# A language-model block on one core: two selection passes per dense chunk in place of four, TensorE's order chosen by array form, and four dense heads in some tiles

## What was changed

- Selection: the sources of a pair of dense heads are laid out in groups of 64 rows, three bf16 parts of the score and the ranks for 16 entries, so that one transposed block carries everything that four chunks need. A chunk then takes two matmuls (score, rank) in place of four, and a pair's transposes are 64 matmuls of 64 output rows in place of 8 of 128. They go through eight PSUM banks and eight ScalarE copies in place of two. The table's rows are permuted to suit when the merged table is written at the start, by four transfers in place of one for each table half.
- Dense heads: tiles 0 to 2 of each sequence have four (pairs 2 and 3), all others two. Each pair is one run of 32 chunks. This makes 38 runs and 1216 chunks in place of 32 and 1024, and 2880 gathers in place of 3072.
- Order: the scheduler adds 0.3 to the place of a TensorE step whose array form (64 rows, 64 columns, or full) differs from the step before, and charges 0.09 us for the change. Places and buffers change too: attention 1 up to three tiles ahead in place of two, attention 2 at 1.6 in place of 1.8, nine in place of ten tiles of h1, three buffers for transposed sources.

```diff
-    ND = 2
+    FEW = 3
+    dense = lambda u: (2, 3) if u % T < FEW else (3,)
-    RH = 10
+    RH = 9
-    LATER = 1.8
+    LATER = 1.6
-    FIRST = -4.0
+    FIRST = -30.0
+    ALIKE = 0.3
+    SWITCH = 0.09
+    FORM = dict(s="rows", qp="rows", q2="rows", pv="columns", re="columns", da="columns")
-    front_at = lambda u: u - 2.0
+    front_at = lambda u: u - min(FRONT, LEAST_FRONT + RAMP * u) if u else FIRST
...
-            for entry in sorted(able[engine]):
+            first = lambda entry: (entry[0] + (ALIKE if engine == "PE" and FORM.get(entry[2][1]) != form.get(engine) else 0), entry[1])
+            for entry in sorted(able[engine], key=first):
...
+                    if engine == "PE":
+                        length += SWITCH if FORM.get(name[1]) != form.get(engine) else 0
+                        form[engine] = FORM.get(name[1])
...
+            dst = kv_table[rows, at * D:(at + 1) * D].rearrange("(a b c) f -> a b c f", a=4, b=NKEYS)
+            src = (keys_table, values_table)[which][rows, :].rearrange("(b a c) f -> a b c f", b=NKEYS, a=4)
+            for a in range(4):
+                act.dma_start(dst[a], src[a]).then_inc(s_table, 16)
...
 # TensorE, da: transposes of the sources
-                        for k in range(n * AT_ONCE, min(4, (n + 1) * AT_ONCE)):
-                            for d in range(ND):
-                                at = k % AT_ONCE * W + d * P
-                                last = nc.tensor.matmul(dst[:, at:at + P], ranks[:, d, :] if k == 0 else below3[:, k - 1, d * P:(d + 1) * P],
-                                                        ident_bf[:], start=True, stop=True)
+                        for k in range(AT_ONCE):
+                            for e in range(2):
+                                at = k * W + e * P
+                                for side, group in enumerate((n // 2, 4 + n % 2 * 2 + k)):
+                                    last = nc.tensor.matmul(dst[side * D:(side + 1) * D, at:at + P], src_parts[:, slot["src", u, pair], e, group, :],
+                                                            ident_bf[:], start=True, stop=True)
...
 # TensorE, db: the selection
-                        for part in range(1, 4):
-                            nc.tensor.matmul(dst[:, 0:W], sel[:, c, :], dT[:, part, :], start=part == 1, stop=part == 3)
-                        nc.tensor.matmul(dst[:, W:2 * W], sel[:, c, :], dT[:, 0, :], start=True, stop=True).then_inc(s_x, 1)
+                        parts = dT[:, slot["dT", u, pair, c // 4], c // 2 % 2 * W:(c // 2 % 2 + 1) * W]
+                        nc.tensor.matmul(dst[:, 0:W], sel[:, 0, c % 2, :], parts, start=True, stop=True)
+                        nc.tensor.matmul(dst[:, W:2 * W], sel[:, 1, c % 2, :], parts, start=True, stop=True).then_inc(s_x, 1)
...
 # VectorE, db: the cutoff
-                        V.scalar_tensor_tensor(e, X[slot["db", u, c]][:, W:2 * W], 0.0, e, ALU.max, ALU.min).then_inc(s_xv, 1)
+                        V.scalar_tensor_tensor(e, X[slot["db", u, pair, c]][:, W:2 * W], float(TOPK), e, ALU.is_lt, ALU.mult).then_inc(s_xv, 1)
```

More of the change, by code:

```diff
@@ L67, in lm_block @@
     GROUPS = U // GT
-    ND = 2
-    NG = H - ND
+    FEW = 3
+    dense = lambda u: (2, 3) if u % T < FEW else (3,)
+    NG = H - 2
+    ng = lambda u: 2 * dense(u)[0]
+    heads_of = [(u, h) for u in range(U) for h in range(ng(u))]
+    nth = {head: n for n, head in enumerate(heads_of)}
+    first_half = lambda u, h: 2 * nth[u, h]
+    runs = [(u, pair) for u in range(U) for pair in dense(u)]
+    MOST = max(2 * len(dense(u)) for u in range(U))
+    run = {key: n for n, key in enumerate(runs)}
     CHUNKS = HROWS // P
     HALF = TOPK // 2
-    W = ND * P
+    W = 2 * P
+    AT_ONCE = BANK // W
+    DA = CHUNKS // (2 * AT_ONCE)
+    ROW_SPAN = HROWS // 4
+    SRC = 3
+    FRONT = 3.0
+    RULES_AT = 3.0
+    LEAST_FRONT = 3.0
+    RAMP = 0.3
+    KEPT = 16
+    NDT = 3
     SLOTS = 4
@@ L121, in lm_block @@
             src = ("ACT", "rx", u // GT) if att == 1 else ("ACT", "q1", u)
-            step(("PE", "qp", att, u), 0.91, place, [src],
+            step(("PE", "qp", att, u), 0.99, place, [src],
                  [("X", ("qp", att, u)), (f"Q{att}", ("q", att, u))] + ([("H1", ("h1", u))] if att == 1 else []),
@@ L141, in lm_block @@
                         takes += [("SS", ("ss", *g), 2 * chunks(u)), ("LEAST", ("least", *g))]
-                    step(("PE", "s", *g, c), 0.03 + 0.267 * n, place, needs, takes,
+                    step(("PE", "s", *g, c), 0.12 + 0.213 * n, place, needs, takes,
                          [("q", att, u)] if p == LAST and c == chunks(u) - 1 else [])
@@ L192, in lm_block @@
             needs = [("DVE", "c", u, n - 1)] if n else [("ACT", "q2", u, 0), ("ACT", "q2", u, 1)]
-            if n == 3 and ND and u:
-                needs.append(("DVE", "du", u - 1))
+            if n == 3 and u:
+                needs.append(("DVE", "du", u - 1, LAST))
             step(("DVE", "c", u, n), length, at + 0.02 + 0.01 * n, needs)
@@ L198, in lm_block @@
         step(("DVE", "wn", u), 0.95, at + 0.36, [("ACT", "we", u)])
[L199 to L203, removed]
-            for d in range(ND):
[L205 to L211, removed]
-            for c in range(CHUNKS):
[L213 to L230, removed]
@@ L232, in lm_block @@
-        for h in range(NG):
+        for h in range(ng(u)):
+            step(("DVE", "row", u, h), 2.2, at + 0.31 + 0.05 * h, [("DVE", "row", u, h - 1) if h else ("DVE", "c", u, end)])
+        step(("DVE", "count", u), 0.5 + 0.55 * (H - ng(u)), at + 0.5, [("DVE", "row", u, ng(u) - 1)])
+        last = ("DVE", "count", u)
+        for pair in dense(u):
+            m = run[u, pair]
+            step(("DVE", "du", u, pair), 1.5, at + 0.6, [last], [("SRC", ("src", u, pair))])
+            last = ("DVE", "du", u, pair)
+            for h in (2 * pair, 2 * pair + 1):
+                step(("DVE", "rank", u, h), 4.6, at + 0.6 + 0.05 * (h - ng(u)), [last], [], [("pks", u)] if h == H - 1 else [])
+                last = ("DVE", "rank", u, h)
+            share = (pair - dense(u)[0]) / len(dense(u))
+            for c in range(CHUNKS):
+                place = u + 0.05 + 0.9 * (share + c / CHUNKS / len(dense(u)))
+                if c % 4 == 0:
+                    n = c // 4
+                    step(("PE", "da", u, pair, n), 0.22, place - 0.05, [("PE", "da", u, pair, n - 1) if n else last],
+                         [("X", ("da", u, pair, n)), ("DT", ("dT", u, pair, n))], [("src", u, pair)] if n == DA - 1 else [])
+                    step(("ACT", "da", u, pair, n), 0.5, place - 0.05, [("PE", "da", u, pair, n)], [], [("da", u, pair, n)])
+                load = ("SP", "tab", u, pair, c)
+                n = m * CHUNKS + c - TAB_SLOTS
+                step(load, 0.1, place - 0.2, [("PE", "dc", *runs[n // CHUNKS], n % CHUNKS) if n >= 0 else ("ACT", "table", 2 * H - 1)], [("TAB", ("tab", u, pair, c))], [], 4.0)
+                needs = [("PE", "db", u, pair, c - 1)] if c else []
+                if c % 4 == 0:
+                    needs.append(("ACT", "da", u, pair, c // 4))
+                step(("PE", "db", u, pair, c), 0.22, place, needs,
+                     [("X", ("db", u, pair, c)), ("E", ("e", u, pair, c))] + ([("ACC", ("acc", u, pair))] if c == 0 else []),
+                     [("dT", u, pair, c // 4)] if c % 4 == 3 else [])
+                step(("ACT", "db", u, pair, c), 0.3, place, [("PE", "db", u, pair, c)])
+                step(("DVE", "db", u, pair, c), 0.37, place, [("ACT", "db", u, pair, c)], [], [("db", u, pair, c)])
+                step(("PE", "dc", u, pair, c), 0.46, place, [("DVE", "db", u, pair, c), load] + ([("PE", "dc", u, pair, c - 1)] if c else []),
+                     [], [("e", u, pair, c), ("tab", u, pair, c)])
+            needs = [("PE", "dc", u, pair, CHUNKS - 1), ("DVE", "wn", u)]
+            if m:
+                needs.append(("ACT", "k", *runs[m - 1]))
+            if u >= KEPT:
+                needs.append(("PE", "pv", 2, T - 1, pair, halves(T - 1) - 1))
+            step(("ACT", "dd", u, pair), 0.6, u + 1.0, needs, [], [("acc", u, pair)])
@@ L233, in lm_block @@
+        for h in range(ng(u)):
             for half in range(2):
-                n = (u * NG + h) * 2 + half
+                n = first_half(u, h) + half
                 needs = [("DVE", "row", u, h)]
@@ L259, in lm_block @@
             step(("ACT", "k", u, pair), 0.18, u + 1.05, [("PE", "k", u, pair)], [],
-                 [("k", u, pair)] + ([("ring", u)] if pair == LAST and ND else []))
+                 [("k", u, pair)] + ([("ring", u)] if pair == LAST else []))
     for g in range(GROUPS):
-        at = g * GT - 4.0
+        at = front_at(g * GT) - RULES_AT if g else FIRST
         if g:
@@ L311, in arrange @@
         idle = set(order)
+        form = {}
         events = []
@@ L451, in lm_block @@
         vT = sb("vT", [P, NG // 2, P])
[L453 to L468, removed]
```

(155 more changed lines are left out.)

202 lines of the change are left out of this document (81 added, 121 removed).

## What the kernel has to compute

```python
# embedding: fourier features of the token id, projected, then times one of 100 rules (64x64)
h = tok(x)
# attention 1: 8 heads of 64, causal, softmax over all earlier tokens
h = h + attn(layernorm(h))
# feed-forward: product keys
q = (y @ Wq_pk).reshape(b, n, 2, 8, 32)                   # y = layernorm(h)
sim = einsum('pbnhd,pkhd->pbnhk', q, pk_keys)             # 64 scores for each of two halves
scores, idx = top_k(sim, 16)
score = scores[0][..., :, None] + scores[1][..., None, :]  # 16 x 16 sums
index = idx[0][..., :, None] + 64 * idx[1][..., None, :]
final, at = top_k(score, 16); ind = index[at] + head * 4096
w = softmax(final)
k = sum_k w * keys_table[ind];  v = sum_k w * values_table[ind]   # for each token and head
out = h + causal_attention(y @ Wq / 8, k, v) @ Wo          # attention 2
```

## The kernel as it stood

| what | value |
|---|---|
| time, median of 3 runs | 4583.27 us (4581.92 to 4585.09) |
| the profiled execution's own time | 4588.69 us |
| its span | 4586.8 us |
| TensorE matmul busy | 3964.2 us, 86% |
| VectorE busy | 3308.1 us, 72% |
| GpSimd busy | 3152.4 us, 69% |
| ScalarE busy | 2847.8 us, 62% |
| mean granted TensorE clock | 0.938 |

### Profiler output for the unedited kernel

How to read it: one execution, slowest core, us unless ns; L and a number is a source line. 1 busy time by engine, 2 the same in 40 slices (tenths; PEclk the granted TensorE clock), 3 DMA queues, 4 the chain that set the end, 5 groups by cost and what they waited for, 6 DMA issues and landing times.

```text
span 4586.8 us, 91460 instructions
## 1 busy us (share of the span) xinstructions
PE 3964.2 (86%) x30281; PEld 2715.4 (59%) x30281; DVE 3308.1 (72%) x13584; ACT 2847.8 (62%) x7546; POOL 3152.4 (69%) x3189
## 2 busy tenths in 40 slices
PE   5677979899998989888898888898999988898898
PEld 2365656666665656555655666665666665566665
DVE  5888698868877577567768668887787746855733
ACT  1354756566766666665665666666677666676665
POOL 7477777777777677654744777777677777777670
PEclk8788989999998999999999999998999999999999
DMA  9143333323333222221322333332233332222230
GB/s 202 39 113 101 92 83 94 104 74 81 89 86 91 79 69 77 68 67 55 86 62 62 93 96 87 91 97 81 74 91 83 96 83 67 67 79 76 77 86 6
DMA packets 513432, 378.98 MB, mean 83 GB/s; under 512 B 198852, under 2 KB 461124, under 8 KB 512964
## 3 DMA queue, kind: packets, MB, share of 16 engines
q0 software_dynamic: 101376, 203.64, 17.0%
q1 hardware_dynamic: 345796, 152.71, 11.9%
q10 hardware_dynamic: 65792, 16.78, 1.6%
HBM read 370.21 MB, written 19.41 MB: 85 GB/s over the span
## 4 chain that ended last, share of the span: by engine, by line
PE 32%; DVE 10%; ACT 5%; issue 2%; POOL 1%; DMA 0%; DVEq 0%; ACTq 0%; POOLq 0%
PE bank L954 6%; PE bank L929 6%; PE bank L939 6%; PE bank L1061 4%; PE bank L1031 3%; PE bank L1050 3%; ACT SS L773 2%; DVE SS L1228 2%; ACT G L839 1%; PE bank L994 1%; POOL G L748 1%; ACT PT L779 1%; DVE E L1337 1%; PE bank L1051 1%; DVE ranks L1321 1%
## 5 line engine op out<-in xcount | busy, mean ns | idle before, releaser
L748 POOL DMA_INDIRECT G<-kv_table,row_u x3072 | 3051.6, 993 | 1287.4 <-issue 892.1
L839 ACT ACTIVATE G<-G,weight 128x128 f32<-128x128 f32 x3072 | 971.9, 394 | 60.2 <-DMA G<-kv_table,row_u 59.9
L779 ACT COPY PT<-bank 128x512 f32<-128x512 f32 (+1 forms) x1152 | 636.5, 558 | 468.5 <-PE bank L939 459.8
L1061 PE MATMUL bank<-tab,E 128*128 128x128 f32 x4096 | 714.7, 301 | 123.1 <-DVE E L1337 122.3
L939 PE MATMUL bank<-ident,SS 128*128 128x128 f32 x4352 | 717.3, 288 | 89.5 <-ACT PT L779 37.2
L1061 PEld LDWEIGHTS bank<-tab,E 128*128 128x128 f32 x4096 | 572.2, 202 | 291.3 <-issue 284.6
L939 PEld LDWEIGHTS bank<-ident,SS 128*128 128x128 f32 x4352 | 507.9, 146 | 315.4 <-issue 153.7
L773 ACT ACTIVATE SS<-SS,least 128x384 f32<-128x384 f32 (+15 forms) x512 | 610.7, 1196 | 102.3 <-DVE least L1228 101.7
L1337 DVE SCALAR_TENSOR_TENSOR E<-bank,E 128x256 f32<-128x256 f32 x1024 | 417.9, 420 | 322.9 <-ACT E L865 308.5
L1228 DVE CUSTOM_DVE_ANT_0 SS<-bank,causal,least 128x512 f32<-128x512 f32 (+3 forms) x768 | 468.6, 648 | 251.8 <-PE bank L929 243.4
L865 ACT ACTIVATE E<-bank 128x256 f32<-128x256 f32 x1024 | 379.7, 381 | 419.9 <-PE bank L1051 414.4
(11 more groups left out here) (193 smaller groups left out, 4696.7 us busy)
## 6 DMA issues: line engine op xcount, KB each, us to landing
tab<-kv_table SPq DMA_DIRECT2D x1024, 128.0 KB
G<-kv_table,row_u POOLq DMA_INDIRECT x3072
rule_buf<-in_L_tok_rule_transform SPq DMA_DIRECT2D x160, 80.0 KB
kv_table<-in_L_ffn_keys_table ACTq DMA_DIRECT2D x8, 1024.0 KB
kv_table<-in_L_ffn_values_table ACTq DMA_DIRECT2D x8, 1024.0 KB
emb_kept<-SS SPq DMA_DIRECT2D x6, 258.0 KB, 3.4
emb<-emb_kept SPq DMA_DIRECT2D x6, 258.0 KB, 2.7
out_rows<-obuf SPq DMA_DIRECT2D x32, 32.0 KB
```

The lines of the kernel that those rows point to most:

```text
L748: pool.indirect_dma_start(G[:, n % SLOTS, r, :], None, kv_table, bass.IndirectOffsetOnAxis(ap=row_u[:, u % RING, c:c + 1], axis=0),).then_ ...
L779: nc.scalar.copy(PT[:, slot["pt", *g, j], 0:width], X[slot["tr", *g, j]][:, 0:width]).then_inc(s_xa, 1)
L839: last = nc.scalar.mul(G[:, n % SLOTS, r, :], G[:, n % SLOTS, r, :], weight[:, u % RING, h, at:at + 1])
L1061: last = nc.tensor.matmul(ACC[:, cols], E[:, n % NE, cols], tab[:, n % TAB_SLOTS, d, :], start=c == 0 and d == 0, stop=c == CHUNKS - 1, sk ...
```

## Expected

The prediction took TensorE to bound the kernel nearly throughout. About minus 115 us of TensorE work, minus 60 for order by form and minus 25 at the start made minus 200, 4383 us; it forecast 4385, range 4260 to 4525.

## Measured

New time over old: 1.012, so slower.

The kernel became slower: 4641.69 us median of 4 runs (4631.48 to 4645.85) against 4584.18 us before, a ratio of 1.012 (95% interval 1.010 to 1.014).

A forecast was written before the change was run, and what follows sets the result against it.

The forecast's parts named there:

- The change is worth what it takes out of TensorE's stream, plus what it gains at the start.: Whole kernel: the time saved equals TensorE work removed plus the gain at the program's start, together minus 200 us.
- The sum: TensorE's stream and program start: about minus 115 us of work, minus 60 for order, minus 25 at start; minus 200 us.
- At the start six tiles hand 192 gathers from GpSimd to TensorE, which is idle there: Program start: TensorE, idle 42 us in the stretch 115 to 229 us, takes over 192 gathers' work; minus 25 us.
- Selection: minus 330 us of TensorE: Selection matmuls: four per chunk over 1024 chunks cost 811 us, two per chunk over 1216 cost 481; minus 330 us.
- Order by form: minus 60 us: TensorE's order: grouping like forms removes a third of about 180 us idle at weight loads of 64-column products; minus 60 us.
- TensorE bounds the kernel nearly throughout ... no other engine above 416 of 573 us: From 1147 to 1720 us: TensorE busy 520 of 573 us, no other engine above 416; only the start differs.
- The strongest way to the other side: Added VectorE and ScalarE steps lengthen the cutoff chain, earlier first-attention work delays the second: about 4640 us; slower 0.14.

## Looking back

### Why the prediction was wrong

It forecast 4385 us; the change took 4641.69. **The main cause of the slower time is the four dense heads in tiles 0 to 2 of each sequence.** With two dense heads everywhere, and all else of the change kept, the kernel took 4434.11 us: the four heads cost 208 us, 110 in the first sequence (4544.11 us with them there alone) and 98 in the second. The rest of the change gained 154 us on the kernel before.

**"The change is worth what it takes out of TensorE's stream, plus what it gains at the start." This is the step that failed.** The sum took 175 us out of TensorE's stream and 25 us of idle time at the start. TensorE's busy time did fall, by 68 us. But TensorE idled for 111 us more, not 25 less, so the span grew by 43. The clock took part: by the mean granted clock (0.938 before, 0.926 after) TensorE was at the lower of its two levels, 1.2 GHz, for 571 us before and 689 after, and matmuls of the gather sums start 213 ns apart there in place of 109. With busy time at the lower level counted half, an estimate from these traces, TensorE's work fell by 131 us, and 63 us of that went back to the clock. Why the clock was lower was not tried. The plainest case is the new selection alone, with two heads everywhere and without the new order and places: it took 84 us out of TensorE's busy time, and the kernel took 87 us longer (4675.80 us), with TensorE idle for 162 us more. Its saving shows only together with the new order; why is not settled.

By the prediction's own prices, the six extra pairs of dense heads were plus 206 us of TensorE work, less the 25 at the start: plus 181, and they measured 208. All the rest of the change was minus 380, and measured 154. So the larger part of the miss lies outside the four heads: in the size of the selection, and in idle time and clock.

**"At the start six tiles hand 192 gathers from GpSimd to TensorE, which is idle there": minus 25 us. This part of the step was tried by itself, and nothing was gained.** The idle time was real (42 us in one stretch of 114) but no dense run can use it: the first selection matmul comes only at about 225 us, after rows and ranks have been found by VectorE, which is busy 94 of those 114 us. From there a dense chunk passes four engines in turn (selection, exponential, cutoff, table product), and dense runs follow one another through one accumulator: the six runs of tiles 0 to 2 stand back to back. From the first selection matmul to the last table product of tile 2 the change needs 427 us, with two heads per tile 316. Of the 111 us more, 96 are busy time of TensorE and 15 idle time; its share is 79% and 77%. So the extra work did not go into idle time, and the kernel took 110 us longer with four heads in these three tiles alone. The gathers saved are worth little: 192 at 1.25 us from start to start are 240 us of GpSimd, but GpSimd then waited 657 us for other engines in place of 216 with two heads. That the runs are limited by this chain, and by the single accumulator rather than by its hand-overs, was not tried.

**"Selection: minus 330 us of TensorE" was mis-sized.** It halved a sum of busy times, and a busy time of 282 ns overlaps with the next matmul's. By the starts in the trace, full-array matmuls of the selection follow each other after 0.109 us at the upper clock level, so four to two passes are worth 1024 x 4 x 0.109 less 1216 x 2 x 0.109 = 181 us, and the fall of the summed busy time was 125. With 768 more table matmuls at the same spacing (84), 1216 pairs of half-width transposes in place of 256 full ones, at 0.056 us each (54), and 192 fewer gather sums (21), TensorE gains 64 us with four heads in six tiles, where the sum had 115. With two heads everywhere the same count gives minus 180. PE rows from the timeline (start, length, group), first of the kernel before, then of the kernel after:

```profile
1999.86 0.60 PE L939 MATMUL bank<-ident,SS 128*128 128x128 f32 x4
2000.39 0.66 PE L954 MATMUL bank<-PT,v 128*64 128x128 f32 x8
...
2003.18 0.49 PE L1050 MATMUL bank<-dT,sel 128*128 128x256 bf16 x3
2003.50 0.27 PE L1051 MATMUL bank<-dT,sel 128*128 128x256 bf16 x1
2003.61 0.39 PE L961 MATMUL bank<-WX,zT 128*128 128x128 f32 x2
```

```profile
1206.75 0.39 PE L1077 MATMUL bank<-ident_bf,src_parts 128*64 128x128 bf16 x8
1206.97 0.39 PE L989 MATMUL bank<-PT,x 128*64 128x128 f32 x4
```

Three score matmuls of the selection (L1050) and its rank matmul (L1051) start within 0.43 us (2003.18 to 2003.61, where the next group starts), though their busy times add to 0.76. Eight source transposes (L1077), four pairs, start within 0.22 us. The Trainium skill, "Perfetto Trace Analysis", section "Identifying the Most-Contended Engine", says that the matmul busy share is not a good measure of how close a kernel is to its roofline, because matmuls are pipelined; the trace shows the overlap (282 ns long, 109 ns apart).

**"Order by form: minus 60 us" came out near in size, by another path.** It was a third of the 180 us in which weight loads of the 64-column products stand idle on issue; that idle time fell only from 185 to 152 us, so the size is luck. What was saved is spacing. TensorE's changes of form fell from 3674 to 3005 in the traces. A full-array matmul starts 109 ns after another, but a matmul of the other form 202 ns after it (medians of pairs without a wait between them), 93 ns more: minus 62 us. Above, the four starts of L939 (full array) end at about 2000.19, and L954's half-array group starts at 2000.39. With the form left out of the order there were 4113 changes, 103 us of such spacing more than in the change, and the kernel took 110 us longer (4751.22). With the 64 us of the count above, the form makes 126 us less work for TensorE, close to the 131 estimated from the clock.

**The new places were not counted.** The prediction saw in them only a risk, that earlier first-attention work delays the second. Putting the old places back cost 127 us (4769.17), so beside the rest of the change they are a gain.

**"TensorE bounds the kernel nearly throughout ... no other engine above 416 of 573 us" left out a second pacer.** GpSimd's 415 us do not hold the 0.30 us between one gather and the next, 892 us over the kernel before. In that stretch of 573 us it started 418 gathers, at 1.25 us from start to start 522 us, as much as TensorE's 520. Over the kernel before, 3072 gathers need 3840 us of 4587. Two engines were nearly full, and work taken from one alone need not shorten the kernel.

**The strongest way to the other side named the right time, 4640 us, and half of the path.** It was that added VectorE and ScalarE steps make TensorE wait longer for the cutoff, and that earlier first-attention work delays the second. TensorE's wait for the cutoff was 122 us before and 93 in the change, but 33 with two heads everywhere: the four heads added 60 of it. The second half did not come true, since the new places are a gain. That the number fits is luck.

### What to carry to other kernels

Price a matmul by the distance between starts in a timeline, for its own type and form, and an instruction that issues transfers by its distance too, not by its busy time. Idle time of an engine inside a chain that hands work from engine to engine need not be capacity: before moving work into it, see whether the engine's share rises when work is added (here it stayed at 77 to 79%). When two engines are nearly full, a sum over one of them is not yet a time. A bundle hides its parts: here one part cost 208 us and the rest gained 154.

### What the runs showed of the hardware

A change of the array's form costs TensorE time by itself: 202 ns from start to start in place of 109, from full to half array as from 64 columns back to full (medians; after a long 64-row matmul it cannot be read). The Trainium skill, "TensorEngine Tiling (Array Packing)", section "Key Properties", says that changing the tiling mode drains TensorE; the 93 ns agree with it. Two f32 matmuls of 128 columns on the two column halves start 7 ns apart and the next pair 103 ns later; for the bf16 source transposes it is 7 and 49. So such a pair costs about what one full matmul of its type costs here, 109 and 56 ns.
